# Sorted experts: another order of ScalarE's and VectorE's work in the expert loop

**Trace summary.** How to read it: one execution, slowest core, us unless ns; L and a number is a source line. 1 busy time by engine, 2 the same in 40 slices (tenths; PEclk the granted TensorE clock), 3 DMA queues, 4 the chain that set the end, 5 groups by cost and what they waited for, 6 DMA issues and landing times. The chain is left out here.

```text
span 2530.1 us, 52114 instructions
## 1 busy us (share of the span) xinstructions
PE 2224.8 (88%) x16110; PEld 1882.2 (74%) x16110; DVE 1889.4 (75%) x4920; ACT 1685.3 (67%) x5927; POOL 883.9 (35%) x1046
## 2 busy tenths in 40 slices
PE   2459999997899999996499984999999989999987
PEld 1238998996677777774299973788888779999965
DVE  5947888886677777775877764899999837777744
ACT  4558888986566666665077763888888846666631
POOL 1335555652222222223155534555555201111100
PEclk9569999998999999998599996999999989999988
DMA  6130010000000000001377763111111010000000
GB/s 229 37 128 11 15 17 15 15 12 0 1 1 0 0 0 0 0 0 63 112 261 250 246 181 83 18 19 19 19 19 17 0 44 8 6 6 6 4 1 33
DMA packets 63469, 119.83 MB, mean 47 GB/s; under 512 B 9692, under 2 KB 50920, under 8 KB 61224
## 3 DMA queue, kind: packets, MB, share of 16 engines
q0 software_dynamic: 25680, 63.84, 9.9%
q1 hardware_dynamic: 37720, 55.17, 6.2%
HBM read 100.70 MB, written 18.28 MB: 47 GB/s over the span
## 5 line engine op out<-in xcount | busy, mean ns | idle before, releaser
L1071 ACT ACTIVATE p<-bank,nm 128x128 f32<-128x128 f32 x896 | 320.3, 388 | 73.4 <-DVE nm L1244 73.4
L1395 POOL TENSOR_TENSOR work<-work 128x512 f32<-128x512 f32 x128 | 162.4, 1268 | 520.7 <-DVE work L1224 520.7
L146 PE MATMUL bank<-weights_b_r,qko_r 128*128 128x256 f32 x1792 | 288.7, 289 | 0.0
L146 PEld LDWEIGHTS bank<-weights_b_r,qko_r 128*128 128x128 f32 x1792 | 242.3, 192 | 15.7 <-issue 15.3
L146 PE MATMUL bank<-weights_a_r,qko_r 128*128 128x256 f32 x1280 | 235.6, 307 | 1.4 <-DVE qko_r L1238 1.4
L146 PE MATMUL bank<-weights_a_r,xT_hi 128*128 128x512 f32 (+1 forms) x512 | 205.2, 401 | 9.3 <-DVE xT_lo L1172 4.0
L1244 DVE TENSOR_REDUCE nm<-bank 128x4 f32<-128x512 f32 x256 | 165.0, 686 | 62.9 <-PE bank L928 62.9
L1071 ACT ACTIVATION_READ_ACCUMULATOR p<-bank,nm 128x1 f32 x896 | 203.8, 227 | 0.0
L146 PE MATMUL bank<-weights_b_r,xT_hi 128*128 128x256 f32 (+1 forms) x640 | 192.7, 338 | 0.7 <-ACT qko L1060 0.7
L146 PEld LDWEIGHTS bank<-weights_a_r,qko_r 128*128 128x128 f32 x1280 | 180.1, 191 | 17.2 <-issue 15.1
L928 PEld LDWEIGHTS bank<-qko 64*128 64x128 f32 x2048 | 124.6, 188 | 52.9 <-issue 52.2
(11 more groups left out here) (496 smaller groups left out, 6632.2 us busy)
## 6 DMA issues: line engine op xcount, KB each, us to landing
moe_out<-work SPq DMA_DIRECT2D x47, 256.0 KB, 2.6
weights_b<-l0a_wg_in SPq DMA_DIRECT2D x1, 2304.0 KB, 10.9
X<-x_in SPq DMA_DIRECT2D x1, 2048.0 KB, 18.0
weights_a<-l0x_wq_in SPq DMA_DIRECT2D x1, 2048.0 KB, 12.5
weights_a<-l0x_wo_in SPq DMA_DIRECT2D x2, 1024.0 KB, 19.3
weights_b<-l0f_wq_in SPq DMA_DIRECT2D x1, 2048.0 KB, 8.1
weights_a<-l0f_wo_in SPq DMA_DIRECT2D x1, 2048.0 KB, 14.1
moe_rows<-X SPq DMA_DIRECT2D x4, 512.0 KB, 3.0
```

The costliest lines, as they stand in the source:

```text
L146: mm = nc.tensor.matmul(out, x, y, start=(first and n == 0), stop=(last and n == len(ops) - 1), **kw)
L1071: e = nc.scalar.activation(p_buf(h, a)[:, b, :], PSs[a][:, b * P:(b + 1) * P], ACT.Exp, bias=B.nm[:, j:j + 1], accum_out=B.sums[:, h, j:j ...
L1395: nc.gpsimd.tensor_tensor(B.qr[:, :], B.t1[:, :], B.t2[:, :], ALU.add).then_inc(q_roped.sem, 1)
```

**Starting point.**

| what | before |
|---|---|
| median time | 2530.05 us |
| the profiled execution: its time / its span | 2531.9 us / 2530.1 us |
| first to last start of the up matmuls (L1833) | 1261.9 to 1506.6 us |
| busy in 1300 to 1450 us: TensorE / VectorE / ScalarE | 142.88 / 118.27 / 108.93 us of 150 |
| granted TensorE clock there | 1.00 |
| share of the DMA engines there | 0.73 |

**Reference program.**

```python
def _L0_ffn_ref(x, ln_w, ff_ln_w, wq, wk, wv, wo, wg, w1, w3, w2):
    ...
    h = _rms(x, ff_ln_w)
    logits = h @ wg
    topv, topi = jax.lax.top_k(logits, TOP_K)
    gate = jax.nn.softmax(topv, -1)
    ...
    weights = jnp.zeros_like(logits).at[bidx, sidx, topi].set(gate)
    a = jax.nn.silu(jnp.einsum('bsd,edh->bseh', h, w1)) * jnp.einsum('bsd,edh->bseh', h, w3)
    y = jnp.einsum('bseh,ehd->bsed', a, w2)
    moe = jnp.einsum('bsed,bse->bsd', y, weights)
    return x + moe
```

**Patch.** Within a step ScalarE goes from the order (a high, x high, y copies, down high, up high, silu) to (x high, a high, up high, y copies, silu, down high). VectorE goes from (a low, gate match, x low, down low, up low, product) to (gate match, x low, a low, up low, product, down low). The instructions, their operands and their waits are the same, and the other engines' code is untouched.

```diff
--- before.py
+++ after.py
@@ -1852,6 +1852,12 @@
         @block.scalar
         def _(act):
             def body(s, q, on):
+                if on(1):
+                    b = (q + 1) % 2
+                    act.wait_ge(*turned(s + 2))
+                    if on(-1):
+                        act.wait_ge(*up_done(s))
+                    nc.scalar.activation(flat(x_hi[:, b, :, :]), banks[0][:, :], ACT.Copy).then_inc(x_high.sem, 1)
                 if on(-1):
                     b = (q - 1) % 2
                     act.wait_ge(*prod_done(s))
@@ -1859,11 +1865,12 @@
                         act.wait_ge(*down_done(s - 2))
                     nc.scalar.activation(flat(a_hi[:, b, :, :]), flat(prod[:, b, :, :]), ACT.Copy).then_inc(a_high.sem, 1)
                 if on(1):
-                    b = (q + 1) % 2
-                    act.wait_ge(*turned(s + 2))
+                    nq = (q + 1) % 4
+                    b = nq % 2
+                    act.wait_ge(*chip.expert_in[nq]((s + 1 - nq) * 4 + 16))
                     if on(-1):
                         act.wait_ge(*up_done(s))
-                    nc.scalar.activation(flat(x_hi[:, b, :, :]), banks[0][:, :], ACT.Copy).then_inc(x_high.sem, 1)
+                    nc.scalar.activation(up_hi[:, b, :, :, :], raw[:, nq, 0:2, :, :], ACT.Copy).then_inc(up_high.sem, 1)
                 if on(-2):
                     b = q % 2
                     act.wait_ge(*down_done(s - 1))
@@ -1876,34 +1883,22 @@
                     a.then_inc(y_copied.sem, 1)
                 if on(0):
                     b = q % 2
+                    act.wait_ge(*up_done(s + 1))
+                    if on(-2):
+                        act.wait_ge(*a_split(s - 1))
+                    nc.scalar.activation(flat(prod[:, b, :, :]), banks[2 + 2 * b][:, :], ACT.Silu).then_inc(silu_done.sem, 1)
+                if on(0):
+                    b = q % 2
                     act.wait_ge(*chip.expert_in[q]((s - q) * 4 + 16))
                     if on(-2):
                         act.wait_ge(*down_done(s - 1))
                     nc.scalar.activation(down_hi[:, b, :, :], raw[:, q, 2, :, :], ACT.Copy).then_inc(down_high.sem, 1)
-                if on(1):
-                    nq = (q + 1) % 4
-                    b = nq % 2
-                    act.wait_ge(*chip.expert_in[nq]((s + 1 - nq) * 4 + 16))
-                    if on(-1):
-                        act.wait_ge(*up_done(s))
-                    nc.scalar.activation(up_hi[:, b, :, :, :], raw[:, nq, 0:2, :, :], ACT.Copy).then_inc(up_high.sem, 1)
-                if on(0):
-                    b = q % 2
-                    act.wait_ge(*up_done(s + 1))
-                    if on(-2):
-                        act.wait_ge(*a_split(s - 1))
-                    nc.scalar.activation(flat(prod[:, b, :, :]), banks[2 + 2 * b][:, :], ACT.Silu).then_inc(silu_done.sem, 1)
 
             walk(act, body)
 
         @block.vector
         def _(dve):
             def body(s, q, on):
-                if on(-1):
-                    b = (q - 1) % 2
-                    dve.wait_ge(*a_high(s))
-                    nc.vector.tensor_tensor(flat(a_lo[:, b, :, :]), flat(prod[:, b, :, :]), flat(a_hi[:, b, :, :]).bitcast(F32),
-                                            ALU.subtract).then_inc(a_split.sem, 1)
                 if on(1):
                     nq = (q + 1) % 4
                     dve.wait_ge(*chip.rows_in[nq]((s + 1 - nq) * 8 + 32))
@@ -1922,11 +1917,11 @@
                     dve.wait_ge(*x_high(s + 2))
                     nc.vector.tensor_tensor(flat(x_lo[:, b, :, :]), banks[0][:, :], flat(x_hi[:, b, :, :]).bitcast(F32),
                                             ALU.subtract).then_inc(x_split.sem, 1)
-                if on(0):
-                    b = q % 2
-                    dve.wait_ge(*down_high(s + 1))
-                    nc.vector.tensor_tensor(down_lo[:, b, :, :], raw[:, q, 2, :, :], down_hi[:, b, :, :].bitcast(F32),
-                                            ALU.subtract).then_inc(down_split.sem, 1)
+                if on(-1):
+                    b = (q - 1) % 2
+                    dve.wait_ge(*a_high(s))
+                    nc.vector.tensor_tensor(flat(a_lo[:, b, :, :]), flat(prod[:, b, :, :]), flat(a_hi[:, b, :, :]).bitcast(F32),
+                                            ALU.subtract).then_inc(a_split.sem, 1)
                 if on(1):
                     nq = (q + 1) % 4
                     b = nq % 2
@@ -1938,6 +1933,11 @@
                     dve.wait_ge(*silu_done(s + 1))
                     nc.vector.tensor_tensor(flat(prod[:, b, :, :]), flat(prod[:, b, :, :]), banks[3 + 2 * b][:, :],
                                             ALU.mult).then_inc(prod_done.sem, 1)
+                if on(0):
+                    b = q % 2
+                    dve.wait_ge(*down_high(s + 1))
+                    nc.vector.tensor_tensor(down_lo[:, b, :, :], raw[:, q, 2, :, :], down_hi[:, b, :, :].bitcast(F32),
+                                            ALU.subtract).then_inc(down_split.sem, 1)
 
             walk(dve, body)
```

**Estimate beforehand.** TensorE was taken to nearly bound the expert loop: the 5.25 us step falls to 5.02 us and about 0.05 lower, saving 11 to 13 us over 47 tiles. Predicted 2518 us, range 2512 to 2527 us.

**After the run.** Change in run time: -0.77%.

| what | before | after |
|---|---|---|
| median time | 2529.84 us | 2509.57 us |
| ratio, with its 95% interval | | 0.9923 (0.9907 to 0.9939) |
| the profiled execution: its time / its span | 2531.9 / 2530.1 us | 2509.45 / 2507.7 us |
| first to last start of the up matmuls (L1833) | 1261.9 to 1506.6 us | 1263.2 to 1484.9 us |

The kernel became 20.3 us faster. By the two traces this comes from the expert loop: the up matmuls spread over 1506.6 - 1261.9 = 244.7 us before and over 1484.9 - 1263.2 = 221.7 us after, 23.0 us less in 47 tiles. The two profiled spans differ by 22.4 us, of which about 2 us are the profiled execution of before, which lay 1.9 to 2.1 us above its medians.

What follows compares the result with a forecast made beforehand.

Steps and rivals of the forecast that it cites:

- The wait goes away: Expert loop, before the up matmuls: TensorE's 0.23 us idle a step for VectorE's low up weights vanishes, ready about 1 us earlier.
- TensorE's own work: Expert loop step: up 2.98, down 1.44 and transposes 0.60 us make 5.02 us of work in a 5.25 us step.
- the transposes: End of TensorE's step in the expert loop: counted as 0.60 us of its 5.02 us of work.
- The listed idle time: TensorE, after the transposes and before the next up matmuls: 0.23 us a step.
- the place of the up weights ahead of the output copies: ScalarE's step: up weights ahead of copies (2 x 471 ns) and down weights make the low part about 1 us earlier.
- the engines' busy time: Expert loop: VectorE's 4.1 and ScalarE's 3.8 us of work a step both still fit under 5.0 us.
- The rival: GpSimd's expert fetch lands too late; ScalarE stands about 0.3 us a step, ending at 2533 us; no separate chance given.

**Why the prediction was right on the wait and wrong on its size.**

The main cause: before the change a ring of ScalarE and VectorE took 5.25 us a step, and TensorE waited at its end for the low part of the up weights. The change shortens the ring below TensorE's own 4.74 us: the low part of the up weights is now done 1.1 us before the up matmuls that read it. TensorE then runs almost without a wait: about 0.5 us less in each of the 47 tiles, 23.0 us less from the first to the last up matmul, 20.3 us in the median.

**The wait goes away.** The forecast was that TensorE's wait for VectorE's low part of the up weights would vanish. That was right: recorded waits in front of the up matmuls and their weight loads, counted together, fell from 28.9 us in 81 times to 1.0 us in 2 times.

**TensorE's own work was mis-sized, and this is the step that failed.** The forecast added 2.98 us of up, 1.44 of down and 0.60 of transposes to 5.02 us of work, and so only 0.23 us, at most 0.28 us, to be won in a step (11 to 13 us in all; 2518 us, where 2512 to 2527 was the range). Measured, the sum is 2.94 + 1.45 + 0.35 = 4.74 us. The term that was off is the transposes: their 0.60 us runs to the listed end of the last one, but the next up matmul, when it need not wait, starts 0.25 us before that. The listed idle time was too small by as much. Before the change the next up matmul started 0.83 us after the first transpose, now 0.35 us after: the wait had cost 0.48 us. The weight load of the same up group had shown it: in the timeline of before it stood idle for 0.47 us until VectorE released it, where the matmul's row has 0.23 us. The Trainium skill says in "TensorE: Matmul & The Clock Gate", Part 2, "Step-by-step: what each phase is for", that the drain of one matmul overlaps the fill of the next; the 0.35 us against 0.60 us agrees.

That 4.74 us is TensorE's own pace was tested: with two of twelve down matmuls left out of each tile the step fell to 4.51 us, and the kernel from 2509.56 to 2500.65 us. That is 8.9 us where 11 were expected, and by the trace some steps are longer there because ScalarE waits for a store of the output.

**Why the up weights come in time.** The forecast credited the place of the up weights ahead of the output copies. With the up weights ahead of the copies alone the kernel took 0.9913 of the time of before, so it does suffice. But it is not what is special: with only the down weights put at the end it took 0.9896, and with only x put ahead of a 0.9921, the up weights behind the copies in both. What the forecast left out is the ring (x is the turned rows, a the product that goes into down, high and low their parts): a high, x high, copies, down high, up high on ScalarE, then up low and the product on VectorE, 0.53 + 0.48 + 0.71 + 0.53 + 1.09 + 1.20 + 0.71 = 5.25 us by their starts. Each part opens this ring or shortens it by about half a us, and 0.51 us is all that there is between the ring and TensorE. With the down weights at the end alone, or the up weights ahead alone, the step was 4.74 us. With x ahead of a alone it was 4.88 us on the mean, since x high then waits for TensorE's transposes and a ring over three engines and two steps takes about 9.8 us. The forecast set the engines' busy time (3.8 and 4.1 us of a step) against the step and found that both fit; an engine that is free a fifth of the time or more can still set the step, when its idle time lies inside a ring.

**The rival did not come about.** It was that experts' weights would land too late. They are indeed asked for later within the step, and land after 6.6 us in place of 5.1, but no wait of ScalarE for them is recorded.

**What to carry to other kernels.**

Where two engines hand work back and forth in a loop, follow the starts once round until the same instruction comes again: if that sum is the step, the ring sets it, whatever the busy shares say, and taking one link out gives the gain, down to the next bound; parts of such a change do not add up. The next bound can be another ring: look at what the first instruction of the shortened ring waits for now. To find that next bound, take a busy engine's work from start to start of its groups, not from the listed durations, since the end of a pipelined group overlaps the next. Where a wait stands on a matmul and a longer one on its weight load, the longer was nearer to what it cost here: 0.23 us and 0.47 us were listed, and 0.48 us was won.

**What the hardware showed that was not expected.**

GpSimd's issue of a gather of rows took 961 ns on the mean before the change, 1435 ns after it, with single issues of up to 1.81 us, and 1087 ns with two matmuls fewer (1300 to 1450 us). No engine was recorded as waiting for it there. The starts give a hint. From 1380 to 1420 us the long issues, 1.73 to 1.85 us in the kernel after and in the one with only the up weights put ahead, all begin 0.2 to 0.3 us into VectorE's low part of the up weights. In the kernel before, the issues of the weights begin within 0.02 us of that instruction's start and take 0.94 us. With two matmuls fewer, the row gathers beside it begin up to 0.3 us ahead of it or about 1 us into it and take 0.94 to 1.10 us. Why the issue stretches was not settled.
